# A two-layer vision tower: ReLU through a buffer and a ring of quarters, batched queries and keys, norms earlier

## The edit

Feed-forward: ScalarE does relu(x + b1) from PSUM into a buffer `hr` in SBUF; VectorE makes the rounded part and the rest from `hr`, two eighths at a time. `hhi` and `hlo` hold six quarters (of two eighths each) in a ring instead of four. `bias_ffn`, `nb1` and `bias_2` are gone, and b2 comes by a DMA. On TensorE `w2` stands behind `w1` in the turn, on VectorE norm 1 and its statistics stand one turn earlier and ahead of the ReLU's halves, and the residual last. Attention 1: `q_` and `q0` handle two tiles at once, `kv_` makes keys for three tiles at once (values still by the tile), and `kb0` spreads three at once. Memory: `q6` is gone, second-block weights share space with `low` and load after the quantisation, and `v1` keeps four tiles, so `v6_` waits for the store of v. The router's `G9` and `rank9` stand later in their turns.

```diff
+SLOTS = 6
+VBUF = 4
+K_TILES = 3
...
-        hhi = sb("hhi", [128, FC, 2, RP], F32R)
-        hlo = sb("hlo", [128, FC, 2, RP], F32R)
+        hhi = sb("hhi", [128, SLOTS, 2, 2, RP], F32R)
+        hlo = sb("hlo", [128, SLOTS, 2, 2, RP], F32R)
...
+        hr = cut(early, [PC * D], [128, 2, 2, 2, RP])
...
+        def slot(t, n):
+            return (2 * t + n) % SLOTS
+
+        def slot_free(t, n):
+            return 2 * ((2 * t + n - SLOTS) // 4 + 1) if 2 * t + n >= SLOTS else 0
...
-            def relu_(t, n, on, name):
-
+            def halves(t, n, on):
+
+                tiles = min(2, T - t // 2 * 2)
                 dve.wait_ge(s[on], t + 1)
-                if t == 0:
-                    dve.wait_ge(s["pool_set"], 6)
-                if t >= 2:
-                    dve.wait_ge(s["w2"], 2 * (t // 2))
-                l = link(dve, "hi", 4 * t + 2 * n)
-                for i in range(2):
-                    f, tiles, src = eighth(t, n, i)
-                    l(v.tensor_scalar(hhi[:, f, 0:tiles, :], src, b1f[:, 1, f, :], None, ALU.max), i == 1)
-                for i in range(2):
-                    f, tiles, src = eighth(t, n, i)
-                    last = v.scalar_tensor_tensor(hlo[:, f, 0:tiles, :], src, b1f[:, 1, f, :],
-                                                  hhi[:, f, 0:tiles, :].bitcast(F32), ALU.max, ALU.subtract)
-                last.then_inc(s[name], 1)
+                r, hi = hr[:, n, :, 0:tiles, :], hhi[:, slot(t, n), :, 0:tiles, :]
+                if slot_free(t, n):
+                    dve.wait_ge(s["w2"], slot_free(t, n))
+                l = link(dve, "half", 4 * t + 2 * n)
+                l(v.tensor_copy(hi, r))
+                l(v.tensor_tensor(hlo[:, slot(t, n), :, 0:tiles, :], r, hi.bitcast(F32), ALU.subtract), False)
...
+            def relu_(t, n, on, name):
+
+                act.wait_ge(s[on], t + 1)
...
+                if t >= 1:
+                    act.wait_ge(s["half"], 4 * (t - 1) + 2 * n + 2)
+                for i in range(2):
+                    f, tiles, src = eighth(t, n, i)
+                    last = a.activation(hr[:, n, i, 0:tiles, :], src, ACT.Relu, bias=b1f[:, f, :])
+                last.then_inc(s[name], 1)
...
             def q_(t):
-                pe.wait_ge(s["xT2"], t + 1)
+
+                if t % 2:
+                    return
+                p, tiles = t // 2, min(2, T - t)
+                pe.wait_ge(s["xT2"], t + tiles)
...
                     for c in range(DC):
-                        last = m_.matmul(ps[:, 0, m * RP:m * RP + R], wq0[:, c, cols], xT[:, t, c, 0:R],
-                                         start=(c == 0), stop=(c == DC - 1))
+                        last = m_.matmul(dst, wq0[:, c, cols], xT[:, t:t + tiles, c, 0:R], start=(c == 0), stop=(c == DC - 1))
                 last.then_inc(s["q"], 1)
 
             def kv_(t):
-                pe.wait_ge(s["xs"], t + 1)
+                n = min(K_TILES, T - t)
+                pe.wait_ge(s["xs"], t + n if t % K_TILES == 0 else t + 1)
                 if t >= 1:
                     pe.wait_ge(s["vm0"], t)
-                    pe.wait_ge(s["kb0"], t)
-                for m in range(DC):
-                    for c in range(DC):
-                        m_.matmul(ps[:, 1, 256 + 64 * m:256 + 64 * m + KK], wk0[:, c, m * 128:(m + 1) * 128],
-                                  xsT[:, t, c, 0:KK], start=(c == 0), stop=(c == DC - 1))
+                    pe.wait_ge(s["kb0"], (t - 1) // K_TILES + 1)
+                if t % K_TILES == 0:
+                    for m in range(DC):
+                        at_ = 256 + m * K_TILES * KK
+                        for c in range(DC):
+                            m_.matmul(ps[:, 1, at_:at_ + n * KK].rearrange("p (t k) -> p t k", t=n),
+                                      wk0[:, c, m * 128:(m + 1) * 128], xsT[:, t:t + n, c, 0:KK], start=(c == 0),
+                                      stop=(c == DC - 1))
...
-            def bias_ffn(n):
-
-                pe.wait_ge(s["smx0"], 2 * T)
-                pe.wait_ge(s["quant"], 4)
-                add_bias(ps[0:R, 3, 0:D], R, B2_AT)
-                for f in range(FC):
-                    last = m_.matmul(ps[0:R, 3, 0:D], b1f[:, 0, f, :].broadcast_to([128, R]), w2q[:, f, :].bitcast(F32),
-                                     start=False, stop=(f == FC - 1))
-                last.then_inc(s["bias_ps"], 1)
...
             def w2(t):
-                pe.wait_ge(s["loa"], 2 * (t // 2) + 2)
-                pe.wait_ge(s["lob"], 2 * (t // 2) + 2)
-                if t == 0:
-                    pe.wait_ge(s["bias"], 2)
+                pe.wait_ge(s["half"], 4 * (2 * (t // 2) + 2))
                 if t >= 1:
                     pe.wait_ge(s["h5"], t)
                 for f in range(FC):
+                    q = (4 * (t // 2) + f // 2) % SLOTS
                     for x in (hhi, hlo):
-                        last = m_.matmul(ps[0:R, 3, 0:D], x[:, f, t % 2, 0:R], w2q[:, f, :],
+                        last = m_.matmul(ps[0:R, 3, 0:D], x[:, q, f % 2, t % 2, 0:R], w2q[:, f, :],
                                          start=(f == 0 and x is hhi), stop=(f == FC - 1 and x is hlo))
...
             # TensorE's order
-                  (only(w2, 0), AT_FFN + 5), (T5, AT_FFN + 1), (only(w2, 1), AT_FFN + 4),
-                  (bias_ffn, AT_FFN + 3, 1), (lambda t: w1(t, 0, "loa", "w1a"), AT_FFN + 3, T + 1),
-                  (lambda t: w1(t, 1, "lob", "w1b"), AT_FFN + 3, T + 1), (pj, 1), (gamps, 13, 1), (bias_rows, 13, 1), (G, AT_CHOICE + 4),
+                  (T5, AT_FFN + 1),
+                  (lambda t: w1(t, 0, "ra", "w1a"), AT_FFN + 3, T + 1),
+                  (lambda t: w1(t, 1, "rb", "w1b"), AT_FFN + 3, T + 1),
+                  (only(w2, 0), AT_FFN + 5), (only(w2, 1), AT_FFN + 4), (pj, 1), (gamps, 13, 1), (bias_rows, 13, 1), (G, AT_CHOICE + 4),
...
             # VectorE's order
-            sweep((rope, AT_QKV + 3), (lambda t: norm(t, 1), AT_FFN + 1), (only(h5, 1), AT_FFN + 5),
-                  (only(h5, 0), AT_FFN + 5), (gw_v, 0, 1), (whole(rank9), AT_ROUTE + 2),
...
-                  (lambda t: norm_stats(t, 1, "h4", 1), AT_FFN), (rank, AT_CHOICE + 4),
...
-                  (lambda t: relu_(t, 0, "w1a", "loa"), AT_FFN + 3, T + 1),
-                  (lambda t: relu_(t, 1, "w1b", "lob"), AT_FFN + 3, T + 1),
+                  (lambda t: norm(t, 1), AT_FFN), (lambda t: norm_stats(t, 1, "h4", 1), AT_FFN - 1), (xlo_, AT_FFN + 1),
+                  (lambda t: halves(t, 0, "ra"), AT_FFN + 3, T + 1), (lambda t: halves(t, 1, "rb"), AT_FFN + 3, T + 1),
+                  (only(h5, 0), AT_FFN + 5), (only(h5, 1), AT_FFN + 4),
```

More of the change, by code:

```diff
@@ L170, in vit_tower @@
         gam = sb("gam", [128, 8])
-        b1f = sb("b1f", [128, 2, FC, 1])
+        b1f = sb("b1f", [128, FC, 1])
         bvf = sb("bvf", [128, 2, DC, 1])
@@ L179, in vit_tower @@
         xT = sb("xT", [128, T, DC, RP])
-        q6 = sb("q6", [128, T, DC, RP])
-        v1 = sb("v1", [R, T, D])
+        folded = sb("folded", [128, 2 * DC * HG * K_TILES * KK])
+        late = sb("late", [128, 2 * F])
+        v1 = sb("v1", [R, VBUF, D])
         t_idx = sb("t_idx", [W3, 1], I32)
@@ L212, in vit_tower @@
         kbd7 = cut(early, [0], [128, 2, DC, HG, R])
+        hr = cut(early, [PC * D], [128, 2, 2, 2, RP])
+        gW = cut(folded, [0], [128, PC, D])
+        kbd0 = cut(folded, [0], [128, 2, DC, HG, K_TILES * KK])
+        low = cut(late, [0], [128, 2, F])
+        at = [0]
+        wqkv_l = cut(late, at, [128, DC, 3 * D])
+        wo_l = cut(late, at, [128, DC, D])
         at = [0]
@@ L224, in vit_tower @@
         at = [0]
[L225 to L226 removed]
+        qT0 = cut(arena_a, at, [128, 2, DC, 2, RP])
         vm0 = cut(arena_a, at, [2 * KK, 5, D])
@@ L251, in vit_tower @@
             q kv q0 kb0 vm0 S0 smx0 ex0 sum0 pn0 pt0 PT0 pv0 oT0 op0 h4
-            T5 xhi xlo w1a w1b hi loa lob w2 h5
+            T5 xhi xlo w1a w1b ra rb half w2 h5
             T6 xT6 qkv rope rope_sum v6 tq qz
@@ L317, in eighth @@
         def eighth(t, n, i):
-            pair, f = t // 2, 2 * (2 * (t % 2) + n) + i
-            tiles = min(2, T - 2 * pair)
+            f, tiles = 2 * (2 * (t % 2) + n) + i, min(2, T - t // 2 * 2)
             return f, tiles, ps[:, 1 + n, 2 * i * RP:(2 * i + tiles) * RP].rearrange("p (n r) -> p n r", n=tiles)
+        def slot(t, n):
+            return (2 * t + n) % SLOTS
+        def slot_free(t, n):
+            return 2 * ((2 * t + n - SLOTS) // 4 + 1) if 2 * t + n >= SLOTS else 0
         at = [0]
@@ L404, in _ @@
                 load(brow[n:n + 1, :], bpart[:, n, :], s["brow"])
-            for dst, at_, n in ((b1f[:, 0, :, 0], 0, F), (bvf[:, 0, :, 0], BV_AT, D), (bvf[:, 1, :, 0], BV1_AT, D)):
+            for dst, at_, n in ((b1f[:, :, 0], 0, F), (bvf[:, 0, :, 0], BV_AT, D), (bvf[:, 1, :, 0], BV1_AT, D)):
                 sp.dma_start(dst, wide_rows[0, at_:at_ + n].rearrange("(c p) -> p c", p=128),
@@ L423, in _ @@
```

(76 more changed lines are left out.)

49 lines of the change are left out of this document (18 added, 31 removed).

## The computation

```python
h = tokens(x)                                  # LN, patches @ W_proj, LN, cls, positions
# block 1: attention with 16 heads of 16; the keys are the top 30% of the tokens by an importance MLP
h = h + softmax(mask(Q @ K.T / 4)) @ V @ wo.T + bo
# block 2: feed-forward with ternary weights
Wq = clip(round(W / (mean(abs(W)) + 1e-5)), -1, 1)
h = h + relu(LN(h) @ Wq1.T + b1) @ Wq2.T + b2  # 256 -> 1024 -> 256
# block 3: attention over the tokens, rotary queries and keys
h = h + attention(LN(h)) @ Wp + bp
# block 4: a router picks few tokens, which go through one attention and feed-forward layer
h = h + routed(LN(h))
```

## The kernel as it stood

| | before |
|---|---|
| median of 3 runs | 409.87 us (406.7 to 419.34) |
| profiled execution | 398.35 us |
| its span | 396.5 us |
| TensorE busy (PE) | 334.3 us, 84% |
| VectorE busy (DVE) | 249.0 us, 63% |
| ScalarE busy (ACT) | 128.0 us, 32% |
| GpSimd busy (POOL) | 169.9 us, 43% |
| mean granted clock of TensorE | 0.911 |

### Profiler output for the unedited kernel

One profiled execution on the slowest core, in us unless ns is written; L12 is line 12 of the kernel. 1 busy time (PEld: TensorE's weight loads), 2 busy tenths in 40 slices (PEclk: granted clock), 3 DMA queues, 4 the chain that ended last, 5 costly groups with the idle time before them and its releaser, 6 DMA issues.

```text
span 396.5 us, 7552 instructions
## 1 busy us (share of the span) xinstructions
PE 334.3 (84%) x2748; PEld 266.8 (67%) x2748; DVE 249.0 (63%) x694; ACT 128.0 (32%) x334; POOL 169.9 (43%) x282
## 2 busy tenths in 40 slices
PE   2988998989999989875676998999999955957875
PEld 1866886886778767775675956577677843625664
DVE  2477797587845778657557164666656779277630
ACT  3023675422343333100000033655666631121210
POOL 1386867285412373131132034486765862220101
PEclk9998998987999999997859599999999996666998
DMA  8919930000000000000000002101111112070000
GB/s 221 258 17 311 244 110 0 2 2 0 2 2 1 2 2 2 0 2 1 0 0 2 0 14 67 39 13 36 54 53 36 39 48 66 4 246 20 12 0 10
DMA packets 16857, 19.19 MB, mean 48 GB/s; under 512 B 4441, under 2 KB 14135, under 8 KB 16822
## 3 DMA queue, kind: packets, MB, share of 16 engines
q1 hardware_dynamic: 16726, 18.52, 16.5%
q0 software_dynamic: 96, 0.20, 0.2%
HBM read 16.13 MB, written 2.56 MB: 47 GB/s over the span
## 4 chain that ended last, share of the span: by engine, by line
PE 60%; DVE 23%; issue 6%; POOL 5%; DMA 2%; ACT 1%; SPq 1%; DVEq 0%; POOLq 0%
PE ps L1358 7%; PE ps L1386 5%; PE ps L1344 4%; PE ps L1412 3%; PE ps L1287 3%; PE ps L1315 3%; PE ps L1104 3%; PE ps L1241 2%; PE ps L1389 2%; PE ps L1150 2%; DVE hhi L766 2%; DMA arena_a<-in_patches 2%; PE ps L1255 2%; PE ps L1430 2%; PE ps L1252 2%
## 5 line engine op out<-in xcount | busy, mean ns | idle before, releaser
L463 POOL TENSOR_SCALAR rs<-mv 111x1 f32<-111x1 f32 x66 | 17.1, 258 | 127.2 <-DVE mv L607 106.9
L464 POOL TENSOR_TENSOR rs<-rs,mhalf 111x1 f32<-111x1 f32 x66 | 37.5, 568 | 5.5
L1358 PE MATMUL ps<-w2q,hhi 128*111 128x256 f32 x88 | 27.7, 339 | 10.3 <-issue 7.9
L746 DVE TENSOR_TENSOR h<-ps,h 111x256 f32<-111x256 f32 x33 | 13.6, 419 | 35.3 <-PE ps L1315 19.8
L1150 PE MATMUL ps<-q,arena_a 128*111 128x256 f32 x132 | 32.0, 395 | 0.0
L766 DVE TENSOR_SCALAR hhi<-ps,b1f 128x224 fp32r<-128x224 f32 (+1 forms) x48 | 18.4, 424 | 17.3 <-PE ps L1344 17.0
L1358 PEld LDWEIGHTS ps<-w2q,hhi 128*111 128x111 f32 x88 | 19.3, 219 | 12.7 <-issue 12.7
L1150 PEld LDWEIGHTS ps<-q,arena_a 128*111 128x111 f32 x132 | 23.4, 184 | 5.0
L1358 PE MATMUL ps<-w2q,hlo 128*111 128x256 f32 x88 | 26.7, 328 | 0.0
L1344 PE MATMUL ps<-xhi,w1q 128*128 128x224 f32 (+1 forms) x96 | 25.4, 302 | 1.2 <-DVE hlo L769 1.2
L536 POOL TENSOR_TENSOR h<-h,row 111x256 f32<-111x256 f32 x33 | 24.2, 732 | 2.3 <-ACT row L1037 2.3
(11 more groups left out here) (241 smaller groups left out, 847.9 us busy)
## 6 DMA issues: line engine op xcount, KB each, us to landing
arena_a<-in_patches SPq DMA_DIRECT2D x10, 336.0 KB, 8.6
wide<-v_hbm SPq DMA_DIRECT2D x22, 96.0 KB
v_hbm<-v SPq DMA_DIRECT2D x11, 96.0 KB, 1.7
wide<-in_W1T SPq DMA_DIRECT2D x1, 1024.0 KB, 8.3
wide<-in_W2T SPq DMA_DIRECT2D x1, 1024.0 KB, 12.7
wide<-in_w1f SPq DMA_DIRECT2D x1, 1024.0 KB, 5.0
wide<-in_w2f SPq DMA_DIRECT2D x1, 1024.0 KB, 7.4
out<-h SPq DMA_DIRECT2D x10, 96.0 KB
```

Source lines behind the costliest of these rows:

```text
L463: l(g.tensor_scalar(rs[:, t, 0:1], mv[:, t, 1:2], LN_EPS, None, ALU.add))
L464: l(g.tensor_tensor(rs[:, t, 1:2], rs[:, t, 0:1], mhalf[0:R, :], ALU.pow), shift)
L1358: last = m_.matmul(ps[0:R, 3, 0:D], x[:, f, t % 2, 0:R], w2q[:, f, :], start=(f == 0 and x is hhi), stop=(f == FC - 1 and x is hlo))
```

## Measured

Faster: a run takes 6.2% less time than it did.

The kernel after takes 372.85 us (median of 10 runs, 368.44 to 381.62) against 409.61 us for the kernel before (10 runs, 394.16 to 419.34). The ratio is 0.9376 with a 95% interval of 0.9283 to 0.9469, which is 25.6 us of 409.6 (21.8 to 29.4 by the interval); the medians alone lie 36.8 us apart. The comparison leaves out executions in the chip's slower state, the medians don't, hence the two figures.

What follows compares the result with a forecast made beforehand. The prediction took TensorE's waits and low clock to limit the first feed-forward and TensorE's work to bound the attention before it: 409.9 - 20 (feed-forward) - 7 (attention) = 383 us, range 370 to 397.

Steps and rivals of the forecast that it cites:

- TensorE and VectorE took turns in the feed-forward, and the change breaks this: First feed-forward, 165 to 230 us: w2 waits for its pair's ReLU, the next ReLU for that w2; the change ends this.
- 16 and 10: First feed-forward: a pair takes 16 us now and about 10 after, with 1.5 to 2.5 us of stalls.
- 20 us there: First feed-forward: 26 us saved over 4.4 pairs, counted as 20 since the clock may dip still.
- ScalarE's ReLU: First feed-forward: ScalarE, nearly idle, does bias and ReLU and frees the PSUM bank; VectorE only copies and subtracts from SBUF.
- the earlier norm: First feed-forward: the norm comes a turn earlier; TensorE's wait for the normalised tile was 6.6 us; no separate saving given.
- 0.9 us of VectorE a half: First feed-forward: VectorE's copy and subtraction from SBUF estimated at 0.9 us a half, against 4 x 0.43 = 1.7.
- 0.6 us a tile for the residual between two w2: First feed-forward: the wait left after the change, the residual between two w2 on the same bank, about 0.6 us a tile.
- 7 us from the first attention: First attention, bound by TensorE: 13 us of its work taken out, 7 counted, as softmax on VectorE comes next.
- The folded bias: Before the feed-forward: removing the folded feed-forward bias takes 3.7 us of work off TensorE.
- its 13 us: First attention: TensorE work taken out, K loads about 7 us, q loads about 2.5, folded feed-forward bias 3.7.
- The way to the other side: Feed-forward: three engines lengthen hand-overs, TensorE stays at half clock, batching bursts stall the attention; near 412 us; slower by over 2% 0.03.

## Looking back

### Why the prediction was right, and where its sum was off

The forecast was 383 us, 27 less than 409.9: 20 from the feed-forward, 7 from the first attention. The kernel came to 372.85 us by the median and to 0.9376 of the time before by the comparison (25.6 us). The main cause is the one that was named, TensorE's waits in the feed-forward: that stage shrank from 90.8 to 73.7 us, 17.1 of the 22.0 us between the two traces. TensorE stood idle for 8.2 us less of it, and its clock, 0.98 instead of 0.85 on average, gave the other 8.9. A second cause, worth 8.4 us, was missed. It made up for a first attention that brought 3.9 us instead of 7 and for the stretch ahead of its first scores, which took 7.3 us longer, so that the sum came out near the forecast is in part luck.

- **TensorE and VectorE took turns in the feed-forward, and the change breaks this: right.** TensorE waited 7.9 us for the halves of the ReLU, 6.6 for the normalised tile and 2.2 for the residual; after, 2.1, none and 7.8. The clock, 0.66 to 0.78 from 180 to 230 us before, was 1.00 up to 200 us and 0.89 in the next 15. From pair to pair w2 took 15.4 us before and 11.4 after, where the forecast said 16 and 10 and kept some back.
- **20 us there: the size was about right (17.1), the weights of its parts were not.** The argument began with ScalarE's ReLU and gave the earlier norm a clause. Put back one at a time, the early norm was worth 13.0 us of this stage (86.7 against 73.7), w1 ahead of w2 on the ring 9.6 (83.3), and the rectified buffer with ScalarE's ReLU 4.8 (78.5, with the product of b1 and W2 left out, which the kernel before makes ahead of this stage). They add up to 27.4, more than 17.1, so they overlap: one of these waits left alone holds TensorE longer than it did beside the others. With norm 1 late TensorE waited 11.6 us for it (6.6 before the change) and the clock fell to 0.77 from 200 to 215 us.
- **0.9 us of VectorE a half: too low.** It measured 0.56 for the rounded part and 0.68 for the rest, 1.24 us together, against 1.7 before. Alone they take 0.39 and 0.63; when they start while GpSimd adds the bias row to h, most take 0.92 to 1.11. So VectorE was relieved of 0.5 us a half and not of 0.8. What the buffer still brings is that w1 no longer waits for its banks: 5.7 us with the four reads of PSUM, none after.
- **0.6 us a tile for the residual between two w2: the size was right (7.8 us, 0.7 a tile), its make-up was not.** It is one wait a pair, of 1.39, 2.12, 1.84, 1.85 and 0.61 us. Only the last is the residual's own; in the other four it stands on VectorE behind a half's rounded part and rest, which the new order puts ahead of it. It is the largest wait left in this stage.
- **7 us from the first attention: right only in one part.** The folded bias (3.7 us of TensorE) stood between the last scores and the first w1, and that gap fell from 8.2 to 3.8 us, the whole of it. From the first to the last scores, though, the traces show 62.2 us before and 62.7 after. Over the last five tiles, at a clock of 0.97 to 1.00, the batching does what was reckoned, 24.5 us against 28.4, and with queries and keys by the tile again 28.7. Over the first five it was 37.7 us after against 33.4 before. VectorE limits these steps: in both kernels four instructions of 1.3 us that quantise the weights stand ahead of its softmax steps. The shorter work of TensorE became a longer wait for them there, 6.1 us against 2.6, TensorE was 7.5 of 10 us busy from 85 to 95 us, and the clock after was 0.76, 0.84 and 0.72 in the three stretches of 10 us from 95 to 125 (before: 1.00 in each). This is not chance of one execution: three other kernels with the batching took 37.7 us too, and two more 35.8 and 39.2. The forecast had halved its 13 us for just this (softmax on VectorE as the next limit), and that was not enough. The kernel with one tile at a time took 376.55 us in all, which the spread of the runs doesn't separate from 372.85; that batching as such loses the time in the first five is argued from the waits and not shown.
- **The step that was left out: the router's order.** The change also moves two of the router's steps to the end of their turns, and the forecast gave this no term. Before, the matmul of the router's ranks (G9) at the head of TensorE's turn waited 7.9 us for the token weights, 5.4 of them in this stretch, and the projection of the second attention waited 3.3 us for a residual behind the ranks' own work (rank9) on VectorE. With only these two put back the kernel took 382.47 us, and the stretch from the last scores to the last projection 32.8 us against 22.8 (31.2 before the change). Both waits could have been read off TensorE's waits of the whole trace before: they were among its longest.
- **The way to the other side, a longer chain of hand-overs under a low clock (412 us): it did not happen.** ScalarE had the time, 48 activations of 0.43 us over a stage of 74, and TensorE's wait for the halves fell.

### What to carry to other kernels

When engines run fixed lists, read each engine's wait together with what stands ahead of the awaited step in the other engine's list: a step that nothing needs soon (ranks of the router, a copy, a residual) belongs behind the ones that TensorE waits for next, and reordering, with a longer ring of buffers, gave most of this gain. Ask of a reordered diff what every moved line was holding up, in all stages, not only in the one that the change is named after. Put several waits of one stage back one at a time before crediting any: here the three parts summed to 27.4 us where the stage gained 17.1.

### What the runs showed of the hardware

VectorE's instructions within SBUF and GpSimd's get in each other's way. Three windows of the kernel after, VectorE's rows and then GpSimd's (start, length in us):

```profile
186.93 0.39 DVE L776 CAST hhi<-early 128x448 fp32r<-128x448 f32 x1
187.35 0.63 DVE L777 TENSOR_TENSOR hlo<-early,hhi 128x448 fp32r<-128x448 f32 x1
187.89 0.92 DVE L776 CAST hhi<-early 128x448 fp32r<-128x448 f32 x1
194.02 1.06 DVE L776 CAST hhi<-early 128x448 fp32r<-128x448 f32 x1 [0.34 <-ACT early L1055]
195.12 1.04 DVE L777 TENSOR_TENSOR hlo<-early,hhi 128x448 fp32r<-128x448 f32 x1
210.34 0.27 DVE L776 CAST hhi<-early 128x224 fp32r<-128x224 f32 x1
210.64 0.39 DVE L777 TENSOR_TENSOR hlo<-early,hhi 128x224 fp32r<-128x224 f32 x1
...
187.71 0.85 POOL L543 TENSOR_TENSOR h<-h,row 111x256 f32<-111x256 f32 x1
194.08 1.58 POOL L543 TENSOR_TENSOR h<-h,row 111x256 f32<-111x256 f32 x1
```

The copy of 448 elements takes 0.39 us; started while GpSimd adds (187.71 to 188.56) it ends at 188.81. The subtraction at 187.35, already running when the addition starts, keeps its 0.63 us. From 194 on both are slow, GpSimd's addition 1.58 us where it otherwise takes 0.73. The reads of PSUM (in the kernel with four of them) were steady at 0.44 to 0.45 us for 224 elements. The Trainium skill, "SBUF — State Buffer", section "Terms", says that the two engines arbitrate for a shared port pair and that the loser blocks for the other's whole instruction; the first window agrees. The second does not: the copy at 194.02 started 0.06 us ahead of the addition and still took 1.06 us. The Trainium skill, "VectorE: DVE Perf Modes", section "The perf-mode tier table (the rule you actually need)", gives an fp32 copy within SBUF twice the rate of an operation on two tensors, such as the subtraction here; the trace agrees: from 224 to 448 elements the copy goes from 0.27 to 0.39 us and the subtraction from 0.39 to 0.63, 0.12 against 0.24 us for the same number of elements more.

The clock can stay low while TensorE is never idle: in the kernel with queries and keys made one tile at a time it was granted 0.50 (1.2 GHz) from 65 to 115 us, with 10.00 of 10 us busy in each stretch, after 8.21 of 10 busy from 55 to 65. The first attention cost that execution some 8 us more (70.4 against 62.7), and the same kernel's shortest run took 374.33 us against 385.45 for this one.
